# Order of ScalarE's copies in the attention chain: turned tokens and remote part before or after the value copies

### What does this kernel compute?

```
qkv = x @ qkv_w + qkv_b                        # first attention
local = _local_attention(heads(q), heads(k), heads(v))
rq = x @ rq_w + rq_b ;  rkv = pooled @ rkv_w + rkv_b
lat_out = softmax(rq rk / sqrt(16), masked) @ rv
remote = lat_out @ rout_w + rout_b
gate = sigmoid(local @ gl_w + remote_h @ gr_w)
mixed = gate * local + (1 - gate) * remote_h
return mixed @ out_w + out_b
...
qkv = layernorm(x) @ w_qkv                     # second attention
y = softmax(q k / sqrt(16)) @ v
return y @ w_proj
```

### Which lines change?

In odd steps that have a pair p+2 (t = 1, 3, 5, 7, 9, 11) ScalarE does `feats`, then `remote_out`, then `values_out`. In all other steps the order stays `values_out`, `remote_out`. No other engine's list is changed, and no instruction is added or taken away.

```diff
                     if on(t - 1):
                         heads_out(t - 1)
-                    if on(t + 1):
-                        values_out(t + 1)
                     if odd and pair_on(p + 2):
                         feats(p + 2)
-                    if on(t - 1) and latent(t - 1):
-                        remote_out(t - 1)
+                        if on(t - 1) and latent(t - 1):
+                            remote_out(t - 1)
+                        if on(t + 1):
+                            values_out(t + 1)
+                    else:
+                        if on(t + 1):
+                            values_out(t + 1)
+                        if on(t - 1) and latent(t - 1):
+                            remote_out(t - 1)
                     if on_third(t - 12):
                         third_feats(t - 12)
```

### What does the profiler show before the change?

The page is one execution under the profiler, slowest core; times in us unless marked ns, Lnnn a source line. Parts: engine busy times, 40 slices in busy tenths (PEclk is TensorE's granted clock), DMA queues, the critical chain, the costliest instruction groups (busy, mean ns, idle before and its releaser), DMA issues.

```text
span 1166.9 us, 31400 instructions
## 1 busy us (share of the span) xinstructions
PE 1020.8 (87%) x12940; PEld 806.1 (69%) x12941; DVE 632.4 (54%) x1292; ACT 468.6 (40%) x1354; POOL 234.2 (20%) x522
## 2 busy tenths in 40 slices
PE   7999999979988789998699999998999958746993
PEld 5777777667766656666477777776878746536993
DVE  3777777745777522232277777773424345553441
ACT  2655555555656301111265555662332224330110
POOL 2211211231121210000142111110000030062553
PEclk9999999987999779999799999999999978667997
DMA  7111111099202210011521111105200044012221
GB/s 207 39 45 38 44 41 38 20 261 382 63 2 75 64 47 30 27 36 59 191 69 41 45 38 47 37 21 196 96 1 2 2 137 154 3 36 73 49 47 23
DMA packets 56467, 82.50 MB, mean 71 GB/s; under 512 B 9476, under 2 KB 38047, under 8 KB 56048
## 3 DMA queue, kind: packets, MB, share of 16 engines
q1 hardware_dynamic: 49760, 69.07, 19.3%
q0 software_dynamic: 6576, 11.54, 4.0%
HBM read 69.06 MB, written 13.44 MB: 71 GB/s over the span
## 4 chain that ended last, share of the span: by engine, by line
PE 70%; DVE 7%; issue 7%; DMA 6%; ACT 4%; POOL 4%; SPq 2%; POOLq 0%; DVEq 0%; ACTq 0%
PE bank L439 10%; PE bank L451 9%; PE bank L475 5%; PE bank L1898 5%; PE bank L1608 5%; PE bank L1626 4%; DMA out<-work,L1m_token 4%; PE bank L465 3%; PE bank L527 3%; PE bank L1903 2%; POOL out L2610 2%; PE bank L1956 2%; PE bank L1035 2%; PE bank L504 1%; PE bank L407 1%
## 5 line engine op out<-in xcount | busy, mean ns | idle before, releaser
L606 ACT ACTIVATE big<-bank,softmax_max 128x257 f32<-128x257 f32 x256 | 120.3, 482 | 110.9 <-DVE softmax_max L689 110.9
L439 PE MATMUL bank<-big,xw 128*128 128x256 f32 x512 | 141.2, 400 | 0.7 <-DMA big<-in_ctxT 0.6
L451 PE MATMUL bank<-xw,big 128*128 128x256 f32 x512 | 125.0, 387 | 0.0
L695 DVE COPY big<-bank 128x512 f32<-128x512 f32 x128 | 88.5, 691 | 50.9 <-PE bank L475 50.9
L439 PEld LDWEIGHTS bank<-big,xw 128*128 128x128 f32 x512 | 90.1, 195 | 32.2 <-issue 22.8
L451 PEld LDWEIGHTS bank<-xw,big 128*128 128x128 f32 x512 | 93.4, 192 | 14.6 <-issue 2.8
L336 POOL TENSOR_TENSOR big<-big,last_masks 128x8 f32<-128x8 f32 x64 | 15.9, 248 | 331.4 <-DVE big L721 331.4
L475 PE MATMUL bank<-consts,big 128*128 128x128 f32 x512 | 80.4, 280 | 1.8 <-DVE big L695 1.2
L721 DVE TENSOR_TENSOR big<-big,softmax_inverse 128x1028 f32<-128x1028 f32 x64 | 78.6, 1229 | 2.2
L689 DVE TENSOR_REDUCE softmax_max<-bank 128x4 f32<-128x1028 f32 x64 | 78.1, 1220 | 2.5 <-PE bank L465 1.7
L475 PEld LDWEIGHTS bank<-consts,big 128*128 128x128 f32 x512 | 58.5, 140 | 28.7 <-DVE big L695 20.7
(11 more groups left out here) (333 smaller groups left out, 1956.2 us busy)
## 6 DMA issues: line engine op xcount, KB each, us to landing
big<-in_ctxT SPq DMA_DIRECT2D x64, 257.0 KB, 2.7
big<-in_L_ffn_w SPq DMA_DIRECT2D x16, 1024.0 KB, 19.3
big<-in_L_ffn_w1T SPq DMA_DIRECT2D x8, 1024.0 KB, 13.3
big<-in_L_ffn_w2T SPq DMA_DIRECT2D x8, 1024.0 KB, 12.1
work<-row_slots SPq DMA_DIRECT2D x16, 162.5 KB, 2.4
row_slots<-zeros POOLq DMA_DIRECT2D x2, 1280.0 KB
big<-in_L_attn_Wkv SPq DMA_DIRECT2D x1, 2048.0 KB, 11.5
scratch_in<-zeros POOLq DMA_DIRECT2D x2, 960.0 KB
```

The lines of the kernel that those rows point to most:

```text
L439: t = eng.matmul(bank_k[:, m], wk[:, k, m * P:(m + 1) * P], ctxT[b % 2][:, k, 0:2 * P], start=k == 0, stop=k == DK - 1)
L451: t = eng.matmul(bank_v[:, c], ctxT[b % 2][:, k, c * P:(c + 1) * P], wv[:, k], start=k == 0, stop=k == DK - 1)
L606: t = eng.activation(probs[b % 2][:, r], bank_s[:, r], ACT.Exp, bias=neg_max[:, b % 2, r:r + 1], accum_out=row_sum[:, b % 2, r:r + 1])
L695: eng.tensor_copy(probsT[:, c], bank_pT).then_inc(pT_ready, 1)
```

### How long did it take before?

| what | value |
|---|---|
| time, median of 3 runs | 1167.59 us (1162.94 to 1169.0) |
| profiled execution, its time | 1168.62 us |
| profiled execution, its span | 1166.9 us |
| TensorE matmuls busy | 1020.8 us (87%) |
| VectorE busy | 632.4 us (54%) |
| ScalarE busy | 468.6 us (40%) |
| GpSimd busy | 234.2 us (20%) |
| value copies of the chain (L1256) | first at 240.0 us, last at 382.0 us |
| TensorE busy from 312 to 344 us | 29.11 of 32.00 us |
| TensorE busy from 344 to 384 us | 32.10 of 40.00 us |

### What did the forecast say?

No engine is full in the attention chain; the order of waits sets the pace. Stops of 7.2 us plus 1.8 us for slower TensorE, most reaching the end, gave 1158.6 us, range 1154 to 1164.

### Did it help?

Faster: a run takes 0.72% less time than it did.

The kernel after took 1157.09 us in the median of six runs (1154.29 to 1162.68), the kernel before 1167.3 us in six runs beside it. The ratio is 0.9928, with a 95% interval of 0.9904 to 0.9953: between 5.5 and 11.2 us faster. The forecast was 1158.6 us, in a range of 1154 to 1164.

A forecast was written before the change was run, and what follows sets the result against it.

The forecast's parts named there:

- the token copy sets the output and the remote copy only the gate behind it: Odd-to-even turns: TensorE's output matmul waits for the token copy; the remote copy, also moved forward, feeds the gate behind it.
- their later end, about 1.7 us: Into step 6: value copies end some 1.7 us later, at about 311.4 us; TensorE reads them at 313 us and later.
- The other side that was named: Strongest rival: later value copies delay ScalarE's even-step work, VectorE waits longer for exponentials, stops only move; 1170 us.
- the stop of 2.06 us at the turn into step 4: At 286.62 us, cutting the scores in two while expert weights stream in; no gain counted for it.
- 7.2 us of stops: TensorE's stops at four odd-to-even turns: 1.39 + 1.70 + 2.26 + 1.9 us, with some 0.3 of 2.19 us staying.
- 1.8 us for a slower TensorE: Estimate added because TensorE is slower after a stop: the output took 1.66 against 1.10 us.
- most of it should reach the end: Attention chain: VectorE and ScalarE wait for TensorE, so most of the gain should show in the kernel's time.

### Why was the prediction right, and where two of its terms missed?

**The main cause.** The chain works in steps, and a turn is the change from an odd step to the next even one. In odd steps ScalarE made the eight value copies (2.43 us together) ahead of the copy of the next pair's turned tokens, and TensorE's output matmul of the next step waits for that copy. At four turns of the chain, into steps 6, 8, 10 and 12, TensorE stood 1.39, 1.70, 2.26 and 2.19 us for it. With the token copy ahead three of the stops are gone (under 0.1 us) and 0.27 us of the last is left. Behind two of these stops TensorE had also run at a lower clock, which cost another 3.3 us and is gone too. The chain, from VectorE's row maximum of step 6 to that of step 15, takes 63.43 us where it took 72.42 us. The kernel's time went from 1167.3 to 1157.09 us, ratio 0.9928 (0.9904 to 0.9953).

**How the wait is known, though the profile calls it "issue".** At each such stop compared, in three kernels, the output started 0.09 to 0.10 us after the token copy ended: before, the copy ended at 310.73 us and the output started at 310.83 us; with only half the value copies made it was 307.57 and 307.67 us; with the remote copy ahead of the value copies and the token copy last, 314.47 and 314.56 us. The stop was cut to 0.15 us in the one and stretched to 2.82 us in the other, and the distance stayed. (The scores that end at 309.44 us, ahead of the first of these stops, are those of step 6; the prediction calls them step 5's. Nothing in its sum hangs on that.) The Trainium skill's page Perfetto Trace Analysis, section Per-engine timelines, says that a matmul's record starts when it begins to read its data, after its semaphores are satisfied and it has left the queue, so a wait is not a part of the record. The traces agree: the stop of 1.39 us is only a gap between two records.

**Tokens or remote part.** The prediction said that the token copy sets the output and the remote copy only the gate behind it. Both hold. With the token copy alone moved ahead, the kernel took 1161.96 us (ratio 0.9932), and at the two turns that have a remote part TensorE stood 0.83 and 1.08 us in front of the gate instead. With the remote copy alone moved ahead the kernel became slower, 1172.15 us (ratio 1.0035), because its wait for the remote matmuls (0.80 us) and the copy itself (0.63 us) delayed the token copy by another 1.4 us at each of those turns.

**The value copies can wait.** The prediction held that their later end, about 1.7 us, costs nothing. At the turn into step 6 they ended at 310.91 us, before at 309.68 us, and ScalarE then waited 0.29 us for the gate matmuls. Behind the value copies at the turns into steps 8 and 10 it stood 1.33 and 0.86 us for TensorE's next keys. The other side that was named, in which the stops only move to ScalarE, did not come.

**The first turns.** Nothing was counted for the stop of 2.06 us at the turn into step 4, inside the scores while expert weights stream in, and nothing came: from the row maximum of step 3 to that of step 6 the chain took 33.22 us before and 33.70 us after. With the token copy ahead and the remote part last, the stop stood at the same place (1.98 us); in the kernel after it stood inside the weighted values (1.49 us). What ends these stops the traces don't show. No run tried to take them away.

**The sum, 7.2 us of stops and 1.8 us for a slower TensorE, came to the right 9.0 us by luck: two misses cancel.** The first is the term for the slower TensorE behind a stop, put at 1.8 us in all. It was too small. From the output's start to the first weighted values TensorE took 5.30 us before (329.05 to 334.35) and 3.68 us after (325.60 to 329.28) at the turn into 8, which is 1.6 us beside the stop itself. At the turn into 12 it took 4.45 us before (363.22 to 367.67) and 2.75 us after (355.43 to 358.18), another 1.7 us. That is 3.3 us where 1.8 us was put. Windows of the kernel before over these two stops and the work behind each show the granted clock (fields: stretch, length, busy time of PE, PEld, DVE, ACT and POOL, granted clock, DMA share, GB/s):

```profile
327.34:329.05 1.71, 0.01 (x2) 0.04 (x1) 1.44 (x3) 1.66 (x5) 1.17 (x4) 1.00 0.00 0
329.05:334.35 5.30, 5.30 (x20) 4.44 (x20) 2.40 (x6) 0.80 (x3) 0.98 (x3) 0.68 0.01 3
361.03:363.22 2.19, 0.00 (x0) 0.03 (x1) 1.54 (x3) 2.03 (x6) 0.00 (x0) 1.00 0.01 4
363.22:367.67 4.45, 4.45 (x13) 3.35 (x13) 1.35 (x4) 0.00 (x0) 0.87 (x2) 0.62 0.00 0
```

The windows of the kernel after, again from the output's start to the first weighted values:

```profile
325.60:329.28 3.68, 3.68 (x26) 3.09 (x21) 2.41 (x7) 2.35 (x9) 2.15 (x7) 1.00 0.02 4
355.43:358.18 2.75, 2.75 (x12) 2.16 (x12) 2.45 (x6) 1.92 (x8) 0.34 (x2) 1.00 0.00 0
```

Before, the granted clock was still 1.00 in the two stops and then 0.68 and 0.62 in the mean of the work behind them, so TensorE ran for a part of that work at the lower of its two levels (1.2 of 2.4 GHz); after it was 1.00. The page TensorE: Matmul & The Clock Gate of the Trainium skill, Part 1, names just these two rates, the full and the half one. The trace agrees: with the remote copy ahead, the four output matmuls took 2.04 us after a stop of 2.82 us, and 1.10 us at full clock.

The second miss is the step that "most of it should reach the end", since VectorE and ScalarE wait for TensorE. At the turn into 10 it did not hold: 2.26 us of stop went, but the time from the row maximum of step 10 to that of step 12 fell by only 1.16 us. The timeline of the kernel after behind that turn:

```profile
344.09 0.19 POOL L969 TENSOR_TENSOR vareps<-chain_tiny,rstd 128x1 f32<-128x1 f32 x1
...
344.38 0.48 DVE L1417 SCALAR_TENSOR_TENSOR featT<-x,moments,rstd 128x256 f32<-128x256 f32 x1 [1.20 <-issue]
...
348.75 0.69 DVE L1367 TENSOR_TENSOR work<-bank,softmax_max 128x512 f32<-128x512 f32 x1
...
349.59 0.66 PE L1113 MATMUL bank<-work 64*32 64x32 f32 x55 [0.98 <-DVE work L1367]
...
351.08 0.33 PE L1113 MATMUL bank<-work 64*32 64x32 f32 x9 [0.82 <-issue]
351.34 2.07 PE L1057 MATMUL bank<-xw,work 128*128 128x256 f32 x4
```

And that of the kernel before at the same place:

```profile
356.17 0.66 PE L1113 MATMUL bank<-work 64*32 64x32 f32 x55 [0.28 <-DVE work L1362]
...
358.47 0.27 PE L1113 MATMUL bank<-work 64*32 64x32 f32 x9 [1.65 <-issue]
358.67 1.13 PE L1057 MATMUL bank<-xw,work 128*128 128x256 f32 x4
```

Step 11's weighted values now wait 0.98 us for VectorE's subtraction of the row maxima, 0.70 us more than before: VectorE works without a gap from 344.38 us on and has become the next limit. Ahead of that VectorE itself stood 1.20 us before its normalisation (L1417). By the code it waits there for GpSimd's standard deviations, and it started 0.10 us after the last of these steps (L969) had ended, so GpSimd is part of this limit. From those matmuls to the next row maximum another 0.54 us is lost (5.60 against 5.06 us): the stop between the 55 and the 9 matmuls is shorter, but behind it TensorE runs slowly (2.07 against 1.13 us for the same four matmuls). The two losses are 1.2 us together. With the order changed only at the turns into 10 and 12 the stop between the 55 and the 9 was 1.79 us, with equally slow four matmuls behind it, and just 0.29 us of this turn's gain was left. From the first weighted values behind a turn to the row maximum of step 10 or 15, another 0.2 us is given back behind the turn into 8 and 0.3 us behind the turn into 12, 1.7 us in all. That is about the 1.5 us by which the slow-down term was too small, and so the sum came out at 8.99 us in the trace against the 9.0 us of the forecast.

### What carries over to other kernels?

When an engine stands with no releaser named, compare the start of its next instruction with the ends of what it waits for by the code; a distance that stays the same (here 0.10 us) while the stop changes names the releaser. In a list of copies that one engine makes for another, the one with the nearest reader goes first, and the group that is read a step later (here eight small copies) goes last. A stop can cost more than its length, as TensorE may run slower behind it (here 1.6 us more behind a stop of 1.70 us), and less, as the next engine in line takes a part back (here 1.2 us of 2.26 us): go turn by turn rather than by the sum.

### What did the runs show of the hardware?

- A stop does not always cost clock. Behind one of 1.39 us the four output matmuls took 1.10 us; behind 1.70 us 1.66 us; behind 2.26 us again 1.10 us; behind 2.19 us 1.70 us. The granted clock was 1.00 around the first and the third, and 0.68 and 0.62 in the work behind the other two. In the stop of 2.82 us, with the remote copy ahead, its mean was 0.74, so there it fell while TensorE stood.
- Eight copies of 32 partitions cost ScalarE more than twice as much as one token copy of 128 partitions, made in two halves: 2.43 us for eight of 160 elements in each partition, against 1.02 us for two of 256. The Trainium skill, in VectorE: DVE Perf Modes, section on the TRN2 errata, gives a ScalarE copy out of the accumulation banks 172 cycles at 1.2 GHz beside one per element; worked out from that, an estimate of 277 ns for 160 elements, of which 143 ns are fixed. The trace comes near: in the kernel after the mean is 294 ns for the 160-element form, and 267 ns for the 128-element form (250 ns by the same estimate).
- A stop without a releaser stands between the same 55 and 9 weighted-value matmuls of step 11 in all six kernels: 1.65 us before, 0.82 us after, 1.85 us with the token copy alone ahead, 1.58 us with the remote copy alone ahead, 1.79 us with the order changed at the two late turns alone, and 1.85 us with half the value copies. No wait of the code stands there; what ends it stays open.
